# Sampled convolution on one core: tables with rows of 17, normalisation coefficients made in the masks, and new instruction orders on GpSimd, ScalarE and VectorE

## The chip, the core and the metric

The kernel runs on one core of a Trainium2 chip. The metric is the device time of one execution in microseconds (us). The engines are written as in the profile: PE is TensorE (PEld its weight loads), DVE is VectorE, ACT is ScalarE, POOL is GpSimd, SP is the engine that issues the DMAs. Each engine works through its own list of instructions in order, and they meet only at semaphores.

## The reference

The input has 8 samples of 32 channels of 32x32. It is normalised per channel (group norm with 32 groups of one channel), a 3x3 convolution makes 64 offset planes from it, and each channel is read again at its own grid plus those offsets, bilinearly; the input is added.

```python
offsets = conv(gn(x), W_off)                   # 8 x 64 x 32 x 32, read as (B*C, H*W, 2)
cy, cx = clip(grid + offsets, 0, 31)
y0, y1, x0, x1 = floor(cy), ceil(cy), floor(cx), ceil(cx)
fy, fx = cy - y0, cx - x0
v_t = v_lt + fy * (v_rt - v_lt)
v_b = v_lb + fy * (v_rb - v_lb)
out = x + v_t + fx * (v_b - v_t)
```

## The kernel before

The program is written out by hand: each engine has one list of instructions, and semaphores say what waits for what. A sample is handled as 128 partitions (two halves of the rows, two halves of the columns, 32 channels) of 16x16 points, so an instruction on a plane has 256 elements to a partition, on two planes 512, on three 768.

Offsets are small (under one pixel), so no gather is made. For each sample three difference tables are built from the input with its border: D (to the right neighbour), V (to the lower neighbour), both in one instruction by `both_ways` (`tables` on POOL), and M (the mixed difference) by `mixed_run` (`mixed_table` on POOL). Sample 0 has its tables made by DVE, samples 1 to 7 by POOL. ACT copies M one row on (`next_rows`). The sign of an offset then picks the table entry at the point or at its neighbour: `choose_x` overwrites three planes where the x offset is positive, `choose_y` two planes where the y offset is.

For each sample b the path is: `normalise` (ACT; DVE for sample 0), `zero_rows` (POOL clears the padding rows), the convolution (PE, 3 float32 matmuls), `signs` (ACT, L364, writes `pos`), `choose_x` (DVE, L461), `choose_y` (DVE, L467), `take_ox` (DVE, L479, products with the x offset), `add_vertical_and_both` (POOL, L301, adds for sample b and finishes those of b-1), `take_oy` (DVE, L483), and `finish` (DVE, L495), which adds the result to what `bases` (ACT, L356) put in PSUM. SP stores `res`. `finish` of a sample frees the one `base` bank for `bases` of the next sample. The convolution has five PSUM banks; from sample 5 on it waits until ACT has `save`d an earlier sample's offsets.

Beside this the kernel checks that no offset is above 1: `limit` on ACT (L381, over one or two samples, once for each sign, with a sum into `overs`) or `reduced` on DVE (L488, a maximum, for the samples in `REDUCED`). The sums are joined by DVE (L541), PE and DVE (L544), and SP reads the verdict; a slow exact path follows where it is true, which never runs on these inputs.

The statistics come for four samples at a time (two groups): DVE takes mean and variance (`stats`), POOL raises the variance to -1/2 and multiplies both numbers into a 0/1 mask (`masked_coefs`), a small matmul (`spread`) moves them to the partitions of the two layouts, and DVE copies them out and derives `shift` and `gain` (`shift_gain`, L443 and L445).

DVE's list sets the order of the sample loop:

```python
for b in range(B):
    x_chosen = choose_x(b)
    if b > 2:
        finish(b - 3)
    if b == 1:
        all_coefs(1)
        shift_gain(1)
    y_chosen = choose_y(b, x_chosen)
    if b > 0:
        take_oy(b - 1)
    take_ox(b, y_chosen)
```

Of the kernel before, what the change touches and what calls it, by code (L numbers as in the profile page):

```python
# [32 lines left out]
P = 128  # L33
# [6 lines left out]
ROW = J + 2  # L40
PLANE = ROW * R
TABLE = ROW * (R + 1)
M = 0
D = M + TABLE
# [21 lines left out]
def sampled_conv(nc, x, x_conv, x_point, w_conv, spread_map, grid, out):  # L66
    ctx = ExitStack()
    with ctx:  # L68
# [16 lines left out]
        mask = sb("mask", [P, GROUPS, PER_GROUP, 2])  # L85
        coef = sb("coef", [P, GROUPS, 2, PER_GROUP, 2])
        shift = sb("shift", [P, GROUPS, 2, PER_GROUP])
        gain = sb("gain", [P, GROUPS, PER_GROUP])
# [5 lines left out]
        xb = sb("xb", [P, B, R + 2, J + 2])  # L94
# [9 lines left out]
        overs = sb("overs", [P, len(IN_TURN) + len(REDUCED)])  # L104
# [9 lines left out]
        means = sb("means", [P, B])  # L114
# [28 lines left out]
        s_mv = sem("s_mv")  # L143
        s_std = sem("s_std")
# [3 lines left out]
        s_shift = sem("s_shift")  # L148
# [7 lines left out]
        s_next = sem("s_next")  # L156
# [28 lines left out]
        def blocks(b, first, step, count, row):  # L185

            return bass.AP(tab, b * SIZE + first, [[B * SIZE, P], [step, count], [row, R], [1, J]])

        def runs(b, first, step, count, length):

            return bass.AP(tab, b * SIZE + first, [[B * SIZE, P], [step, count], [1, length]])
# [4 lines left out]
        def _(sp):  # L196
# [25 lines left out]
            load_conv(2)  # L222

# [4 lines left out]
            for i in range(3, len(LOADS)):  # L228
                load_point(i)
                load_conv(i)  # L230
            for b in range(B):
                store(b)
# [28 lines left out]
        def _(pool):  # L261
# [435 lines left out]
```

## Time and profile before

| what | us |
|---|---|
| median of 3 runs (lowest, highest) | 47.09 (46.98, 47.56) |
| the profiled execution, its own time | 47.23 |
| its span, first to last instruction | 45.1 |
| DVE busy | 35.2 |
| PE busy | 31.0 |
| POOL busy | 27.0 |
| ACT busy | 26.8 |

The span is what the profile's clock covers; 2.1 us of the execution's own time lie around it. All times below are counted from the span's start. A busy share is a mean over the whole span, and the program has a loading part, a loop over the samples and a tail, in which different engines set the pace. In the timeline's rows an instruction's duration reaches a little past the start of the next one on its engine, so for a chain on one engine the distance from start to start is the number to add up.

### The profile page before, as it was taken

The page shows a single profiled execution, that of the slowest core. Times are in us where ns is not written, and L with a number is a line of the kernel's source. Part 1 is how long each engine was busy: PE and PEld are TensorE (multiplying, and loading weights), DVE is VectorE, ACT ScalarE, POOL GpSimd, SP SyncE. Part 2 cuts the span into 40 slices and gives each one's busy share as a digit, 9 for nine tenths or more (in the row PEclk, how much of TensorE's full clock was granted, in tenths as well). Part 3 has the DMA queues.
Part 4 walks back from the last instruction along what each step waited for, and adds up shares of the span by engine and source line. Part 5 has one row for each costly group of instructions (what it writes and reads, how often), then busy time and mean ns, then how long its engine had stood idle before and what let it go on. Part 6 is the DMA issues. An engine that isn't in the chain of part 4 may idle for free.

```text
span 45.1 us, 442 instructions
## 1 busy us (share of the span) xinstructions
PE 31.0 (69%) x74; PEld 11.6 (26%) x74; DVE 35.2 (78%) x69; ACT 26.8 (59%) x52; POOL 27.0 (60%) x43
## 2 busy tenths in 40 slices
PE   0999919899999999999997997997991000000010
PEld 0333314433435443424314314314310000000010
DVE  2307806899999999999999989988998099999020
ACT  3900000333698962997499399399099986339910
POOL 3000170499999993099999999999990820740000
PEclk9999999999999999999999999999999999755555
DMA  0298999999999600000003003003003000303420
GB/s 0 78 360 185 288 321 336 372 413 420 424 400 422 240 4 0 0 0 0 0 0 116 0 5 112 7 1 115 0 0 124 0 0 0 116 0 116 150 83 0
DMA packets 3458, 5.87 MB, mean 130 GB/s; under 512 B 384, under 2 KB 1920, under 8 KB 3456
## 3 DMA queue, kind: packets, MB, share of 16 engines
q1 hardware_dynamic: 3456, 5.86, 36.6%
q14 instruction: 2, 0.02, 0.1%
HBM read 4.81 MB, written 1.05 MB: 130 GB/s over the span
## 4 chain that ended last, share of the span: by engine, by line
DVE 37%; POOL 21%; issue 18%; DMA 7%; ACT 7%; ACTq 3%; PE 1%; SPq 1%; POOLq 0%; DVEq 0%
POOL tab L301 8%; POOL tab L253 8%; DMA xs<-x 7%; DVE tab L479 5%; DVE tab L461 5%; DVE tab L467 5%; ACT wx L381 5%; DVE bn L426 4%; DVE tab L258 3%; ACTq L68 3%; DVE res L495 3%; DVE largest L488 3%; POOL xc L271 2%; DVE tab L483 2%; DVE tab L253 2%
## 5 line engine op out<-in xcount | busy, mean ns | idle before, releaser
L630 PE MATMUL ps<-xc,wt 128*128 128x512 f32 x48 | 24.6, 653 | 1.0 <-POOL xc L271 0.8
L630 PEld LDWEIGHTS ps<-xc,wt 128*128 128x128 f32 x48 | 8.6, 189 | 15.7 <-issue 10.5
L253 POOL TENSOR_TENSOR tab<-xb 128x612 f32<-128x612 f32 x7 | 9.3, 1323 | 2.0 <-DMA xb<-x_point 2.0
L461 DVE COPY_PREDICATED tab<-pos,tab 128x768 f32<-128x768 uint32 x8 | 9.1, 1133 | 1.1 <-ACT pos L364 1.1
L342 ACT ACTIVATE xc<-xr,shift,coef 128x512 f32<-128x512 f32 x7 | 5.6, 811 | 6.7 <-DVE gain L445 6.4
L301 POOL TENSOR_TENSOR tab<-tab 128x512 f32<-128x512 f32 x6 | 7.3, 1219 | 3.0 <-DVE tab L479 3.0
L638 PE MATMUL base_bank<-ones,over 128*1 128x1 f32 x2 | 0.2, 163 | 9.4 <-DVE over L541 9.4
L467 DVE COPY_PREDICATED tab<-pos,tab 128x512 f32<-128x512 uint32 x8 | 6.5, 810 | 0.1
L348 ACT ACTIVATE tab<-tab 128x287 f32<-128x287 f32 x8 | 3.5, 440 | 4.8 <-POOL tab L258 3.5
L612 PE MATMUL ps<-warm 128*128 128x512 bf16 x16 | 5.5, 508 | 1.2 <-DVE warm L418 1.2
L381 ACT ACTIVATE wx<-ps,minus_limit 128x1024 f32<-128x1024 f32 (+1 forms) x6 | 5.7, 959 | 0.0
L364 ACT ACTIVATE pos<-ps 128x512 f32<-128x512 f32 x8 | 4.5, 566 | 1.9 <-PE ps L630 1.8
L479 DVE TENSOR_TENSOR tab<-ps,tab 128x512 f32<-128x512 f32 x8 | 5.5, 681 | 0.0
L356 ACT ACTIVATE base_bank<-xb,shift,gain 128x256 f32<-128x256 f32 x7 | 3.9, 562 | 2.0 <-DVE res L495 2.0
L258 POOL TENSOR_TENSOR tab<-tab 128x305 f32<-128x305 f32 x7 | 4.9, 693 | 0.3
L426 DVE BATCH_NORM_STATS2 bn<-xs 128x6 f32<-128x512 f32 x4 | 2.7, 684 | 2.1 <-DMA xs<-x 2.1
L483 DVE TENSOR_TENSOR tab<-ps,tab 128x256 f32<-128x256 f32 x8 | 3.3, 416 | 0.7 <-POOL tab L301 0.7
L495 DVE SCALAR_TENSOR_TENSOR res<-tab,coef,base_bank 128x256 f32<-128x256 f32 x7 | 3.3, 467 | 0.0
L277 POOL TENSOR_TENSOR mask<-spr,mv 128x4 f32<-128x4 f32 x2 | 0.4, 198 | 4.6 <-DVE mv L428 4.6
L612 PEld LDWEIGHTS ps<-warm 128*128 128x128 bf16 x16 | 1.9, 130 | 3.9 <-issue 2.2
L638 PEld LDWEIGHTS base_bank<-ones,over 128*1 128x1 f32 x2 | 0.1, 80 | 10.3 <-issue 10.3
L271 POOL TENSOR_TENSOR xc<-xc,spr 128x64 f32<-128x64 f32 x7 | 2.2, 327 | 0.0
(40 smaller groups left out, 21.8 us busy)
## 6 DMA issues: line engine op xcount, KB each, us to landing
xr<-x_conv SPq DMA_DIRECT2D x3, 512.0 KB, 7.5
xs<-x SPq DMA_DIRECT2D x4, 256.0 KB, 4.1
y<-res SPq DMA_DIRECT2D x8, 128.0 KB, 1.9
xb<-x_point SPq DMA_DIRECT2D x3, 324.0 KB, 6.7
xr<-x_conv SPq DMA_DIRECT2D x2, 256.0 KB, 4.2
xb<-x_point SPq DMA_DIRECT2D x2, 162.0 KB, 4.4
wt<-w_conv SPq DMA_DIRECT2D x1, 192.0 KB, 4.3
spr<-spread_map SPq DMA_DIRECT2D x1, 133.0 KB, 3.6
```

Source lines behind the costliest of these rows:

```text
L253: on.tensor_tensor(runs(b, D, V - D, 2, TABLE), there, here, ALU.subtract).then_inc(s_dif[b], 1)
L258: on.tensor_tensor(tab[:, b, M:M + TABLE - 1], v[:, 1:], v[:, :TABLE - 1], ALU.subtract).then_inc(s_dif[b], 1)
L301: nc.gpsimd.tensor_tensor(onto, onto, added, ALU.add).then_inc(s_adds, 1)
L342: nc.scalar.activation(xc[:, b, :, 1:W + 1], xr[:, b], ACT.Identity, bias=shift[:, g, 0, i:i + 1], scale=coef[:, g, 0, i, 1:]).then_inc(s_ ...
L381: nc.scalar.activation(over[:, side, b:b + n].rearrange("p b n -> p (b n)"), o.rearrange("p b y n -> p (b y n)"), ACT.Relu, bias=minus_lim ...
L426: done = mark(nc.vector.bn_stats(bn6[:, g, h, :], xs[:, g, h * HALF:(h + 1) * HALF]))
L461: return mark(nc.vector.copy_predicated(blocks(b, M, TABLE_STEP, 3, ROW), signs(b, 1).to_broadcast([P, 3, R, J]), blocks(b, M + 1, TABLE_S ...
L467: return mark(nc.vector.copy_predicated(blocks(b, M, V + 1 - M, 2, ROW), signs(b, 0).to_broadcast([P, 2, R, J]), blocks(b, M_NEXT, V + 1 + ...
L479: nc.vector.tensor_tensor(both, ox, both, ALU.mult).then_inc(s_prod, 1)
L495: return nc.vector.scalar_tensor_tensor(to, part[:, b], coef[:, g, 1, i, 1:], base_of(b), ALU.mult, ALU.add)
L612: nc.tensor.matmul(ps[:, 0].rearrange("p q n -> p (q n)"), warm[:, 0:P], warm[:], start=True, stop=True)
L630: ins = nc.tensor.matmul(ps[:, b % BANKS].rearrange("p q n -> p (q n)"), wt[:, dx, :], xc[:, b, :, dx:dx + W].rearrange("p r (j q) -> p q ...
```

## The change

Six things are done together.

- The tables get rows of 17 entries (`ROW`), which is what the 16 points and a right neighbour need, where they had rows of 18 as the input has. `both_ways` reads 2x18 rows of 17 out of rows of 18, with one extra row of the input; before it read two unbroken stretches of 306. Both write 612 elements. `mixed_run` makes 289 elements for 305, `next_rows` copies 272 for 287.
- The coefficients are finished in the masks: POOL only raises the variance to -1/2 (`power`), DVE writes three mask columns (`masked`: 1/std, -mean/std, and 1/std+1), and the matmul's result needs only a copy. `shift_gain` is gone. The scale and shift of ACT come from `coef` itself.
- The padding rows of sample 0 are cleared by one multiplication on DVE, where two memsets did it.
- POOL, ACT and DVE have their instructions in a new order, written out.
- The limit check of sample 7 moves from DVE (`reduced`) to ACT (two of 512 elements, right after its `signs`); sample 0 stays in `REDUCED`.
- SP's order is the same; the loads of `xb` have 342 elements for 324 to a sample.

```diff
-ROW = J + 2
+X_ROWS, X_ROW = R + 3, J + 2
+X_SIZE = X_ROWS * X_ROW
+ROW = J + 1
 PLANE = ROW * R
-TABLE = ROW * (R + 1)
+MIXED = ROW * (R + 1)
+TABLE = ROW * (R + 2)
...
-REDUCED = 0, 7
+AT_ONCE = 1, LAST
+REDUCED = (0,)
...
         def both_ways(on, b):
-            here = bass.AP(xb, at, [[B * ROW * (R + 2), P], [0, 2], [1, TABLE]])
-            there = bass.AP(xb, at + 1, [[B * ROW * (R + 2), P], [ROW - 1, 2], [1, TABLE]])
-            on.tensor_tensor(runs(b, D, V - D, 2, TABLE), there, here, ALU.subtract).then_inc(s_dif[b], 1)
+            here = bass.AP(xb, at, [[B * X_SIZE, P], [0, 2], [X_ROW, R + 2], [1, ROW]])
+            there = bass.AP(xb, at + 1, [[B * X_SIZE, P], [X_ROW - 1, 2], [X_ROW, R + 2], [1, ROW]])
+            on.tensor_tensor(blocks(b, D, V - D, 2, ROW, R + 2, ROW), there, here, ALU.subtract).then_inc(s_dif[b], 1)
...
-            def masked_coefs(g):
+            def power(g):
                 pool.wait_ge(s_mv, 2 * g + 2)
                 nc.gpsimd.tensor_tensor(std[:, g], mv[:, g, 1:], minus_half[:], ALU.pow).then_inc(s_std, 1)
...
+            def masked(g):
+                dve.wait_ge(s_spr, 16)
+                dve.wait_ge(s_mean, g + 1)
+                dve.wait_ge(s_std, g + 1)
+                nc.vector.tensor_scalar(mask[:, g, RSTD], own, std[:, g], None, ALU.mult).then_inc(s_mask, 1)
+                nc.vector.scalar_tensor_tensor(mask[:, g, SHIFT], own, std[:, g], minus_mean[:, g].to_broadcast([P, PER_GROUP]),
+                                               ALU.mult, ALU.mult).then_inc(s_mask, 1)
+                nc.vector.scalar_tensor_tensor(mask[:, g, GAIN], own, std[:, g], own, ALU.mult, ALU.add).then_inc(s_mask, 1)
...
-            def shift_gain(g):
...
+            x_chosen = choose_x(0)
+            masked(1)
+            y_chosen = choose_y(0, x_chosen)
+            take_ox(0, y_chosen)
+            reduced(0)
+            all_coefs(1)
+            x_chosen = choose_x(1)
...
+                y_chosen = choose_y(b, x_chosen)
+                if b == 2:
+                    finish(0)
+                take_oy(b - 1)
+                take_ox(b, y_chosen)
...
+                if b == LAST - 1:
+                    finish(LAST - 3)
             finish(LAST - 2)
...
+            limit_at_once(7, 0)
+            limit_at_once(7, 1)
+            bases(5)
+            bases(7)
+            limit(5, 2, 0)
+            bases(6)
+            limit(5, 2, 1)
```

Where the order moves, engine by engine. The first place is POOL in the sample loop. In the rows L301 (L297 after the change) is `add_vertical_and_both`, L271 (L276) `zero_rows`, L253 (L258) `tables`, L258 (L262) `mixed_table`; the semaphore of `zero_rows` names the sample. Before, from the addition of sample 1 on:

```order
L301 TENSOR_TENSOR tab<-tab 128x2x16x16 [waits s_prod,s_ver]
L271 TENSOR_TENSOR xc<-xc,spr 128x2x32 [waits s_norm4,s_spr]
L253 TENSOR_TENSOR tab<-xb 128x2x306 [waits s_xb3]
L258 TENSOR_TENSOR tab<-tab 128x305 [waits s_dif4]
L301 TENSOR_TENSOR tab<-tab 128x2x16x16 [waits s_prod,s_ver]
L271 TENSOR_TENSOR xc<-xc,spr 128x2x32 [waits s_norm5,s_spr]
```

After, up to the same addition of sample 1 and on to that of sample 3:

```order
L258 TENSOR_TENSOR tab<-xb 128x2x306 [waits s_xb3]
L262 TENSOR_TENSOR tab<-tab 128x289 [waits s_dif3]
L276 TENSOR_TENSOR xc<-xc,spr 128x2x32 [waits s_norm4,s_spr]
L297 TENSOR_TENSOR tab<-tab 128x2x16x16 [waits s_prod,s_ver]
L262 TENSOR_TENSOR tab<-tab 128x289 [waits s_dif4]
L258 TENSOR_TENSOR tab<-xb 128x2x306 [waits s_xb3]
L297 TENSOR_TENSOR tab<-tab 128x2x16x16 [waits s_prod,s_ver]
L276 TENSOR_TENSOR xc<-xc,spr 128x2x32 [waits s_norm5,s_spr]
L262 TENSOR_TENSOR tab<-tab 128x289 [waits s_dif5]
L276 TENSOR_TENSOR xc<-xc,spr 128x2x32 [waits s_norm6,s_spr]
L297 TENSOR_TENSOR tab<-tab 128x2x16x16 [waits s_prod,s_ver]
```

The tables of samples 4 and 5 and the padding rows of samples 4 and 6 stand one addition earlier than they did; those of the other samples keep their side of it.

The second place is DVE at the first two samples. L461 and L501 are `choose_x`, L467 and L507 `choose_y`, L438 and L484 the copy of the second group's coefficients. Before, samples 0 and 1:

```order
L461 COPY_PREDICATED tab<-pos,tab 128x3x16x16 [waits s_pos,s_next]
L467 COPY_PREDICATED tab<-pos,tab 128x2x16x16 [waits s_dve]
L479 TENSOR_TENSOR tab<-ps,tab 128x2x16x16 [waits s_dve]
L488 TENSOR_REDUCE largest<-ps 128x1
L461 COPY_PREDICATED tab<-pos,tab 128x3x16x16 [waits s_pos,s_next]
L438 COPY coef<-ps 128x16 [waits s_spread]
L443 SCALAR_TENSOR_TENSOR shift<-coef 128x8 [waits s_coef]
L445 TENSOR_SCALAR gain<-coef 128x4
L467 COPY_PREDICATED tab<-pos,tab 128x2x16x16 [waits s_dve]
```

After, the same stretch:

```order
L501 COPY_PREDICATED tab<-pos,tab 128x3x16x16 [waits s_pos,s_next0]
L473 TENSOR_SCALAR mask<-spr,std 128x4 [waits s_std,s_mean,s_spr]
L474 SCALAR_TENSOR_TENSOR mask<-spr,std,minus_mean 128x4
L476 SCALAR_TENSOR_TENSOR mask<-spr,std 128x4
L507 COPY_PREDICATED tab<-pos,tab 128x2x16x16 [waits s_dve]
L519 TENSOR_TENSOR tab<-ps,tab 128x2x16x16 [waits s_dve]
L528 TENSOR_REDUCE largest<-ps 128x1
L484 COPY coef<-ps 128x24 [waits s_spread]
L501 COPY_PREDICATED tab<-pos,tab 128x3x16x16 [waits s_pos,s_next1]
L507 COPY_PREDICATED tab<-pos,tab 128x2x16x16 [waits s_dve]
```

Three small instructions come between the two choices of sample 0, and two leave those of sample 1.

The third place is the end of ACT's list. L364 and L372 are `signs`, L381 and L396 `limit`, L356 and L363 `bases`. Before, from `signs` of sample 7:

```order
L364 ACTIVATE pos<-ps 128x512 [waits s_prod,s_conv]
L381 ACTIVATE wx,overs<-ps,minus_limit 128x1024 [waits s_const,s_ver]
L356 ACTIVATE base_bank<-xb,shift,gain 128x256 [waits s_res,s_shift]
L356 ACTIVATE last_base<-xb,shift,gain 128x256 [waits s_shift]
L356 ACTIVATE base_bank<-xb,shift,gain 128x256 [waits s_res,s_shift]
L381 ACTIVATE wx,overs<-ps,minus_limit 128x1024 [waits s_const,s_ver] x2
```

After:

```order
L372 ACTIVATE pos<-ps 128x512 [waits s_prod,s_conv]
L396 ACTIVATE wx,overs<-ps,minus_limit 128x512 [waits s_conv,s_const] x2
L363 ACTIVATE base_bank<-xb,coef 128x256 [waits s_res,s_coef]
L363 ACTIVATE last_base<-xb,coef 128x256 [waits s_coef]
L396 ACTIVATE wx,overs<-ps,minus_limit 128x1024 [waits s_ver,s_const]
L363 ACTIVATE base_bank<-xb,coef 128x256 [waits s_res,s_coef]
L396 ACTIVATE wx,overs<-ps,minus_limit 128x1024 [waits s_ver,s_const]
```

One of the two long checks now stands ahead of the last `bases`, and two short ones ahead of all three.

## Rows read from the trace of the kernel before

**Rows 1.** The page: busy time, share of the span and instructions of each engine.
```profile
PE 31.0 (69%) x74; PEld 11.6 (26%) x74; DVE 35.2 (78%) x69; ACT 26.8 (59%) x52; POOL 27.0 (60%) x43
```

**Rows 2.** The page: the chain that ended last, share of the span by engine.
```profile
DVE 37%; POOL 21%; issue 18%; DMA 7%; ACT 7%; ACTq 3%; PE 1%; SPq 1%; POOLq 0%; DVEq 0%
```

**Rows 3.** Timeline, POOL, one round of the loop: start, duration, instruction [idle before].
```profile
25.92 1.22 POOL L301 TENSOR_TENSOR tab<-tab 128x512 f32<-128x512 f32 x1
...
27.10 0.30 POOL L271 TENSOR_TENSOR xc<-xc,spr 128x64 f32<-128x64 f32 x1
...
27.35 1.24 POOL L253 TENSOR_TENSOR tab<-xb 128x612 f32<-128x612 f32 x1
...
28.67 0.70 POOL L258 TENSOR_TENSOR tab<-tab 128x305 f32<-128x305 f32 x1
...
29.32 1.22 POOL L301 TENSOR_TENSOR tab<-tab 128x512 f32<-128x512 f32 x1
```

**Rows 4.** Timeline, DVE, the round of sample 4 up to sample 5's choice.
```profile
24.71 1.13 DVE L461 COPY_PREDICATED tab<-pos,tab 128x768 f32<-128x768 uint32 x1
...
25.72 0.46 DVE L495 SCALAR_TENSOR_TENSOR res<-tab,coef,base_bank 128x256 f32<-128x256 f32 x1
...
26.11 0.82 DVE L467 COPY_PREDICATED tab<-pos,tab 128x512 f32<-128x512 uint32 x1
...
27.18 0.42 DVE L483 TENSOR_TENSOR tab<-ps,tab 128x256 f32<-128x256 f32 x1 [0.25 <-POOL tab L301]
...
28.11 1.13 DVE L461 COPY_PREDICATED tab<-pos,tab 128x768 f32<-128x768 uint32 x1
```

**Rows 5.** Timeline, DVE, the choices of samples 2, 3 and 7.
```profile
18.90 1.13 DVE L461 COPY_PREDICATED tab<-pos,tab 128x768 f32<-128x768 uint32 x1
...
20.07 0.80 DVE L467 COPY_PREDICATED tab<-pos,tab 128x512 f32<-128x512 uint32 x1
...
20.75 0.41 DVE L483 TENSOR_TENSOR tab<-ps,tab 128x256 f32<-128x256 f32 x1
...
21.68 1.14 DVE L461 COPY_PREDICATED tab<-pos,tab 128x768 f32<-128x768 uint32 x1
...
36.08 1.12 DVE L461 COPY_PREDICATED tab<-pos,tab 128x768 f32<-128x768 uint32 x1 [1.07 <-ACT pos L364]
```

**Rows 6.** Timeline, DVE and POOL, the coefficients, samples 0 and 1.
```profile
8.35 0.17 DVE L443 SCALAR_TENSOR_TENSOR shift<-coef 128x8 f32<-128x8 f32 x1
...
12.27 1.14 DVE L461 COPY_PREDICATED tab<-pos,tab 128x768 f32<-128x768 uint32 x1
...
12.84 0.55 POOL L281 TENSOR_TENSOR std<-mv,minus_half 128x1 f32<-128x1 f32 x1
...
13.45 0.81 DVE L467 COPY_PREDICATED tab<-pos,tab 128x512 f32<-128x512 uint32 x1
...
15.50 1.14 DVE L461 COPY_PREDICATED tab<-pos,tab 128x768 f32<-128x768 uint32 x1
...
16.59 0.69 POOL L258 TENSOR_TENSOR tab<-tab 128x305 f32<-128x305 f32 x1
...
16.71 0.59 DVE L443 SCALAR_TENSOR_TENSOR shift<-coef 128x8 f32<-128x8 f32 x1
...
17.30 0.80 DVE L467 COPY_PREDICATED tab<-pos,tab 128x512 f32<-128x512 uint32 x1
```

**Rows 7.** Timeline, DVE and ACT, the tail.
```profile
39.66 0.47 DVE L495 SCALAR_TENSOR_TENSOR res<-tab,coef,base_bank 128x256 f32<-128x256 f32 x1
...
40.22 0.57 ACT L356 ACTIVATE base_bank<-xb,shift,gain 128x256 f32<-128x256 f32 x1 [1.49 <-DVE res L495]
...
41.82 1.10 ACT L381 ACTIVATE wx<-ps,minus_limit 128x1024 f32<-128x1024 f32 x1
...
43.04 0.16 DVE L541 TENSOR_REDUCE over<-overs 128x1 f32<-128x10 f32 x1 [1.27 <-ACT wx L381]
```

**Rows 8.** Timeline, PE, the convolutions of samples 2 to 4, back to back.
```profile
14.61 9.18 PE L630 MATMUL ps<-xc,wt 128*128 128x512 f32 x18
```

More of the change, by code:

```diff
@@ L48 @@
 SIZE = V + TABLE
-RUN = PLANE - 1
+SHIFT, RSTD, GAIN = range(3)
+SCALARS = 3 * PER_GROUP
 BANKS = 5
@@ L84, in sampled_conv @@
         std = sb("std", [P, GROUPS, 1])
[L85 to L88, printed above, removed]
+        minus_mean = sb("minus_mean", [P, GROUPS, 1])
+        mask = sb("mask", [P, GROUPS, 3, PER_GROUP])
+        coef = sb("coef", [P, GROUPS, 2, 3, PER_GROUP])
         minus_half = sb("minus_half", [P, 1])
@@ L155, in sampled_conv @@
         s_off = sem("s_off")
-        s_next = sem("s_next")
+        s_next = [sem(f"s_next{b}") for b in range(B)]
         s_base = [sem(f"s_base{b}") for b in range(B)]
@@ L183, in offsets, with blocks @@
             return ps[:, b % BANKS, yx, :].rearrange("q (r j) -> q r j", j=J)
[L185 to L191, printed above, removed]
+        def blocks(b, first, step, count, row, rows=R, cols=J):
+            return bass.AP(tab, b * SIZE + first, [[B * SIZE, P], [step, count], [row, rows], [1, cols]])
         block = ctx.enter_context(nc.Block())
@@ L226, in store @@
                 sp.dma_start(out[:, b], res[:, b].rearrange("p r j -> p (r j)")).then_inc(s_out, 16)
[L228 to L232, printed above, removed]
+            store(0)
+            store(1)
+            store(2)
+            store(3)
+            store(4)
+            store(5)
+            store(6)
+            store(7)
             sp.wait_ge(s_far, 3)
@@ L311, in _ @@
             pool.wait_ge(s_const, 1)
-            masked_coefs(0)
+            power(0)
             tables(1)
@@ L368, in save, with limit @@
                 nc.scalar.activation(off[:, b], ps[:, b % BANKS], ACT.Copy).then_inc(s_off, 1)
-            def limit(b, n, side, now):
-                if b < SAVED and b < now:
+            def limit(b, n, side):
+                act.wait_ge(s_const, 2)
+                if b < SAVED:
                     act.wait_ge(s_off, b + n)
@@ L621, in _ @@
                 if b == 0:
[L622 removed]
+                    pe.wait_ge(s_xc, 1)
                 else:
                     pe.wait_ge(s_edge, b)
[L625 to L626 removed]
+                for g in range(GROUPS):
+                    for layout in range(2):
+                        if COEF_BANK[g][layout] == b:
+                            pe.wait_ge(s_coef, COEF_READ[g][layout])
                 if b >= BANKS:
```

230 lines of the change are left out of this document (124 added, 106 removed).

## The prediction

> **What bounds the kernel now.** I read the busy shares first: DVE leads with 35.2 us of a span of 45.1 [rows 1], and the chain that ended last gives DVE 37% and POOL 21% [rows 2]. A share says little here, so the second view is the timeline of the loop. One POOL round runs from one addition to the next without a gap: 1.18 us from the addition to the padding rows, 0.25 to the tables, 1.32 to the mixed table, 0.65 to the next addition, together 3.40 [rows 3]. In the same round DVE goes from choice to choice in the same 3.40, but it waits for POOL's addition on the way [rows 4]. Its own work is less: 1.01 from the choice in x to the finish, 0.39 to the choice in y, then 0.68 to the product with the y offset where nothing is waited for [rows 5] against 1.07 here, then 0.93 to the next choice: 3.01. A round without a finish is 2.78 (18.90 to 21.68; 1.17 of it from choice to choice) [rows 5]. So POOL paces the middle and DVE has 0.4 to spare in each round. From sample 2's choice to sample 7's it took 17.18 [rows 5], of which DVE's own work is 2.78 + 4 x 3.01 = 14.82; 2.36 is waiting, 1.07 of that in one wait for ACT's signs of sample 7 [rows 5].
>
> The third view is the tail. Sample 5 is finished at 39.66, ACT's last base waits for that, and two long limit checks follow it before the verdict at 43.04 [rows 7]. What starts with that base costs 2.82.
>
> **The change, part by part.** I make the sum against the profiled execution's own 47.23 (span 45.1), which is 0.14 above the median of the runs.
>
> *Start.* POOL loses two mask products, DVE gets three small ones; shift and gain go from DVE's list, and two memsets become one multiplication. Small DVE instructions take 0.17 where POOL is idle [rows 6]. I put the sum at zero, with up to 0.25 to be gained if the first tables start earlier, and leave sample 0's choice in x at 12.27 [rows 6].
>
> *Masks of the second group.* They now stand between sample 0's two choices. In the trace the power ends at 13.39 and the choice in y begins at 13.45 [rows 6], so nothing of the masks can hide there: three small instructions about 0.1 apart make the choice 0.25 later at least. They can cost more. The shift instruction, which reads two operands from SBUF, took 0.17 while POOL was idle and 0.59 while POOL ran a mixed table; it ended at 17.30, POOL's instruction at 17.28 [rows 6]. Two of the new masks also read two SBUF operands, and behind the power POOL has padding rows (0.30), a mixed table (0.70) and tables (1.24) in its list [rows 3]. I take one wait for the padding rows and one for the mixed table, 0.30 + 0.70, less the 0.1 that runs beside: 0.9 later. The ends are 0.25 and, with the tables as well, 2.1.
>
> By the Trainium skill, SBUF — State Buffer, "Who interferes with whom", a DVE instruction with two SBUF inputs and a GpSimd instruction that reads SBUF exclude each other for the whole of whichever began first. The 0.59 row agrees; taken strictly, each of the masks could lose the pair to the next POOL instruction, and the time would be the first rival's 45.3 where the waits that I took give 44.1.
>
> *Shift and gain of the second group* go. They held sample 1's choice in y back: 1.80 after its choice in x [rows 6], 1.17 where nothing stands between [rows 5]. That is 0.63 less; the copy that stays now stands ahead of the choice in x and costs 0.1. Sample 2's choice in x comes at 18.90 + 0.90 - 0.63 + 0.10 = 19.27.
>
> *The loop.* Tables 4 and 5 now come ahead of an addition, in time that POOL had idle, so the additions can start when DVE's products are ready. Then DVE's own work counts: sample 2's round has a finish behind the choice in y, 2.78 + 0.39 = 3.17; sample 3's none, 2.78; samples 4 and 5, 3.01 each; sample 6 two finishes, 3.40. Together 15.37, so sample 7's choice comes at 34.64 (36.08 before [rows 5]).
>
> Is POOL fast enough? The tightest stretch begins with the addition at the end of sample 3's products, 0.1 after sample 4's choice, at 25.3: that addition, tables and mixed table of 6, an addition, padding rows, tables and mixed table of 7, and an addition are 3 x 1.2 + 2 x (1.32 + 0.65) + 0.25 = 7.8 [rows 3], so 33.1. DVE needs it at sample 6's choice plus 1.01 + 0.39 + 0.68, that is 31.24 + 2.08 = 33.3. It holds by 0.2. PE needs 9.18 / 3 = 3.06 for a convolution [rows 8] against DVE's 3.07 for a round (15.37 / 5) and starts ahead, so it just keeps up.
>
> *Rows of 17.* The tables' instruction on POOL reads 36 short rows in place of two long stretches. Its price is bounded by rows: 1.24 for 612 elements as they are, and 1.22 for 512 in rows of 16, that is 2.38 ns for one, or 1.46 for 612 [rows 3]. I take half, 0.11 more, which the slack above covers (cost 0; at 1.46 some 0.2 is lost). It can't be cheaper: the same elements with more breaks. The mixed table gets 16 of 305 elements shorter, 0.03 of its 0.70, and ACT's copy likewise; both are hidden. The choices on DVE keep their elements; the trace has no row with another pitch, and I take no change, with 0.05 for each of 14 choices either way (0.7) as a width.
>
> *Tail.* The maximum of sample 7 leaves DVE, so sample 5 is finished 1.17 + 0.68 + 0.93 = 2.78 after sample 7's choice, from 37.42 (39.66 before [rows 7]). ACT takes it instead as two short checks, 0.7 each as an estimate between half of a long check's 1.10 [rows 7] and all of it. They start when the signs are done, at 34.64 the latest, and sample 7's product in x, which waits for them, comes no sooner than 34.64 + 1.85 = 36.5, so it loses nothing (they end at 36.0). With two bases of 0.55 ACT is at 37.15, the long check that was moved ahead ends at 38.25, and by then sample 5 is finished (37.9). So ACT's list, and no longer DVE's finish, sets the end: the base at 38.25, then 2.82 less one long check of 1.09, or 1.73, to the verdict at 39.98 (43.04 before [rows 7]).
>
> *Sum.* 43.04 - 39.98 = 3.06 from the span. 47.23 - 3.06 = 44.17; by the median's distance I write 44.1.
>
> **The rivals.**
>
> First, the masks alternate with POOL, each of the three behind one POOL instruction, the tables of sample 3 among them. For it speaks that the shift's row did end with POOL's instruction [rows 6]; against it, that three small instructions close together may pass in one go, which no row shows. By the upper end it is 1.2 dearer than what I took: 45.3.
>
> Second, POOL goes on pacing the loop, since tables and padding rows of sample 7 still follow the addition of sample 4 and the slack is only 0.2. Then the 17.18 stays, sample 7's choice comes at 19.27 + 17.18 = 36.45, and with the 5.34 from there to the verdict it ends at 41.79: 1.25 gained, 46.0. Against it: POOL was idle in the stretch where tables 4 now go.
>
> Third, the other side: rows of 17 make the tables on POOL much dearer. Seven of them stand in POOL's one list. The slack is used up at about 0.3 more each; beyond that each 0.1 costs 0.7. It is level with the kernel before at 0.3 + 3.06 / 7 = 0.74 more, and slower by 2% from 0.87 more, a table of 2.1 us. At 2.3 us it gives 47.2 - 3.06 + 7 x 0.76 = 49.5. For it: the pattern is new on POOL. Against: POOL's instruction on rows of 16 costs 2.38 ns an element, not 3.4 [rows 3].
>
> Fourth, the choices get dearer by the odd pitch. At 0.13 for each, 16 of them take 2.1, and the change is worth 2%: 46.2.
>
> **How the numbers follow.** The forecast, with its small widths, has 0.60: 44.1, from 43.3 to 44.9. The first rival has 0.14, the second 0.12, the third 0.06, the fourth 0.08. A range of 43.2 to 46.0 takes in the forecast with the masks' lower end (0.65 less) and the first two rivals, and leaves out the third, the fourth and their mixtures. Two per cent of 47.09, 0.94, is about what a measurement of this kernel can tell from no change. Faster by more than that (under 46.15): 0.60 + 0.14 + most of the second + a little of the fourth = 0.82. Within: 0.11. Slower: 0.07.
>
> **What would show it.** Right: in the loop DVE's choices stand about 3.0 apart and its waits for POOL's addition are gone; POOL has gaps ahead of its additions; the second group's masks end with POOL instructions, near 14.3; sample 7's choice starts near 34.6 without a wait; ACT runs from sample 7's signs to the end with no wait longer than 0.2, and the verdict comes near 40.0. Wrong: POOL without gaps and DVE waiting for L297; tables above 1.5 us; choices above 1.2 us; a choice that waits for ACT's signs or next rows, because ACT's list is now the fullest and a base that waits for a finish stands ahead of them.

## The result and the profile after

The changed kernel takes **43.48 us** (median of 4 runs, 43.14 to 43.79) beside 47.12 for the kernel before (46.98 to 47.56): a ratio of **0.919**, 95% interval 0.909 to 0.929. The forecast was 44.1, in a range of 43.2 to 46.0. The profiled execution's own time is 43.14 and its span 41.4, where they were 47.23 and 45.1. Ratios here and below leave out the executions in the chip's slower state (43.79 is one), so they differ a little from the quotients of the medians.

The page of the changed kernel: busy time by engine, the chain by engine, and the groups that the prediction priced (busy us, mean ns of one | idle before, releaser).

```profile
PE 30.0 (73%) x74; PEld 11.6 (28%) x74; DVE 34.3 (83%) x71; ACT 27.8 (67%) x56; POOL 25.8 (62%) x39
...
PE 45%; ACT 22%; DVE 9%; issue 8%; DMA 7%; ACTq 3%; POOL 1%; DVEq 0%; POOLq 0%
...
L258 POOL TENSOR_TENSOR tab<-xb 128x612 f32<-128x612 f32 x7 | 8.7, 1246 | 2.9 <-DMA xb<-x_point 2.8
...
L501 DVE COPY_PREDICATED tab<-pos,tab 128x768 f32<-128x768 uint32 x8 | 8.8, 1098 | 0.2
L297 POOL TENSOR_TENSOR tab<-tab 128x512 f32<-128x512 f32 x6 | 6.7, 1109 | 1.6 <-DVE tab L519 1.6
...
L507 DVE COPY_PREDICATED tab<-pos,tab 128x512 f32<-128x512 uint32 x8 | 6.2, 780 | 0.1
...
L262 POOL TENSOR_TENSOR tab<-tab 128x289 f32<-128x289 f32 x7 | 5.7, 808 | 0.2
...
L523 DVE TENSOR_TENSOR tab<-ps,tab 128x256 f32<-128x256 f32 x8 | 3.3, 417 | 0.0
```

The last of these groups, on the page of the kernel before:

```profile
L483 DVE TENSOR_TENSOR tab<-ps,tab 128x256 f32<-128x256 f32 x8 | 3.3, 416 | 0.7 <-POOL tab L301 0.7
```

Against [rows 1, 2]: DVE is busier by share (83% of a shorter span), and the chain of this execution has turned from DVE and POOL to PE. DVE's product with the y offset waited 0.7 in all for POOL's additions and waits no more. POOL still waits for DVE's products ahead of its additions (L297, 1.6), as it did before around the loop (3.0). The tables (L258) cost what they did on rows of 18 [rows 3]; the additions and DVE's choices got cheaper, the mixed table (L262) dearer although it is shorter.

Timeline of the changed kernel, DVE and POOL, the round of sample 4:

```profile
24.45 1.09 DVE L501 COPY_PREDICATED tab<-pos,tab 128x768 f32<-128x768 uint32 x1
24.67 1.11 POOL L297 TENSOR_TENSOR tab<-tab 128x512 f32<-128x512 f32 x1 [0.29 <-DVE tab L519]
...
25.73 1.24 POOL L258 TENSOR_TENSOR tab<-xb 128x612 f32<-128x612 f32 x1
...
26.46 0.41 DVE L523 TENSOR_TENSOR tab<-ps,tab 128x256 f32<-128x256 f32 x1
26.79 0.69 DVE L519 TENSOR_TENSOR tab<-ps,tab 128x512 f32<-128x512 f32 x1
...
27.39 1.11 DVE L501 COPY_PREDICATED tab<-pos,tab 128x768 f32<-128x768 uint32 x1
```

This answers to [rows 4]. The product with the y offset (L523) has no wait left, and the round is 2.94 from choice to choice where it was 3.40. POOL's addition began 0.22 after the choice and was done at 25.78, long before DVE needed it.

Timeline of the changed kernel, the tail: the choices in x of samples 2 and 7, ACT's bases and limit checks, the verdict.

```profile
18.57 1.09 DVE L501 COPY_PREDICATED tab<-pos,tab 128x768 f32<-128x768 uint32 x1
...
33.80 0.68 ACT L396 ACTIVATE wx<-ps,minus_limit 128x512 f32<-128x512 f32 x1
33.97 1.08 DVE L501 COPY_PREDICATED tab<-pos,tab 128x768 f32<-128x768 uint32 x1
...
36.67 0.47 DVE L535 SCALAR_TENSOR_TENSOR res<-tab,coef,base_bank 128x256 f32<-128x256 f32 x1
...
37.35 0.56 ACT L363 ACTIVATE base_bank<-xb,coef 128x256 f32<-128x256 f32 x1
...
37.84 1.10 ACT L396 ACTIVATE wx<-ps,minus_limit 128x1024 f32<-128x1024 f32 x1
...
39.07 0.17 DVE L593 TENSOR_REDUCE over<-overs 128x1 f32<-128x11 f32 x1 [0.17 <-ACT wx L396]
```

Sample 7's choice has lost the 1.07 of waiting for signs [rows 5], and the 1.49 and 1.27 that ACT and the verdict waited for in [rows 7] are gone but for 0.17. ACT works without a wait until the verdict, which comes 5.10 after the choice (43.04 - 36.08 = 6.96 before [rows 5, 7]). Put together: sample 2's choice comes 0.33 earlier than before, the way from there to sample 7's choice is 15.40 instead of 17.18, and the rest is 1.86 shorter: 3.97 at the verdict, 3.7 in the span.

What ends last begins on PE. Timeline of the changed kernel, PE and ACT, the convolutions of samples 2 to 7 and the signs of sample 5:

```profile
14.53 17.85 PE L684 MATMUL ps<-xc,wt 128*128 128x512 f32 x36
...
26.60 0.58 ACT L372 ACTIVATE pos<-ps 128x512 f32<-128x512 f32 x1 [0.79 <-PE ps L684]
```

From these signs on ACT's list runs to the verdict in 12.47. The changed kernel's second profile and five of the runs below take 12.45 to 12.51. So the end is set by when sample 5's signs can start. DVE's list is only some 0.3 shorter, which is what DVE waits for the signs of samples 6 and 7.

Timeline of the changed kernel, ACT, POOL and DVE at the masks:

```profile
12.64 0.55 POOL L281 TENSOR_TENSOR std<-mv,minus_half 128x1 f32<-128x1 f32 x1
12.68 1.52 ACT L349 ACTIVATE xc<-xr,coef 128x512 f32<-128x512 f32 x2 [0.26 <-DMA xr<-x_conv]
...
13.33 0.23 DVE L473 TENSOR_SCALAR mask<-spr,std 128x4 f32<-128x4 f32 x1
...
13.60 0.21 DVE L476 SCALAR_TENSOR_TENSOR mask<-spr,std 128x4 f32<-128x4 f32 x1
13.64 0.34 POOL L276 TENSOR_TENSOR xc<-xc,spr 128x64 f32<-128x64 f32 x1 [0.44 <-ACT xc L349]
13.73 0.78 DVE L507 COPY_PREDICATED tab<-pos,tab 128x512 f32<-128x512 uint32 x1
```

The three masks passed in 0.5, while POOL stood waiting 0.44 for ACT's normalised rows (L276 clears the padding rows in them). From the choice in x (12.18) to that in y it is 1.55, where it was 1.18 [rows 6]: 0.37 for the masks. I had taken 0.9. The experiments show that this depends on who comes first.

### The profile page after: what moved, and what is told of

Same layout as the page of the kernel before. It is cut to its first block, busy times and chain, and to the rows that moved or that the text cites. A ratio compares the mean times of both kernels' runs of the same rounds, so it can differ in the third digit from the quotient of the medians.

```text
span 41.4 us, 451 instructions
## 1 busy us (share of the span) xinstructions
PE 30.0 (73%) x74; PEld 11.6 (28%) x74; DVE 34.3 (83%) x71; ACT 27.8 (67%) x56; POOL 25.8 (62%) x39
## 4 chain that ended last, share of the span: by engine, by line
PE 45%; ACT 22%; DVE 9%; issue 8%; DMA 7%; ACTq 3%; POOL 1%; DVEq 0%; POOLq 0%
PE ps L684 43%; ACT wx L396 12%; DMA xs<-x 7%; ACT base_bank L363 5%; DVE bn L462 3%; ACTq L71 2%; ACT tab L355 2%; PE ps L658 2%; POOL std L281 1%; DVE xc L491 1%; ACT last_base L363 1%; ACT pos L372 1%; DVE xc L495 1%; DVE mask L473 1%; DVE mv L464 1%
## 5 line engine op out<-in xcount | busy, mean ns | idle before, releaser
L684 PE MATMUL ps<-xc,wt 128*128 128x512 f32 x48 | 23.8, 647 | 0.2 <-DVE xc L495 0.2
L258 POOL TENSOR_TENSOR tab<-xb 128x612 f32<-128x612 f32 x7 | 8.7, 1246 | 2.9 <-DMA xb<-x_point 2.8
L349 ACT ACTIVATE xc<-xr,coef 128x512 f32<-128x512 f32 x7 | 5.5, 809 | 6.3 <-DMA xr<-x_conv 6.3
L501 DVE COPY_PREDICATED tab<-pos,tab 128x768 f32<-128x768 uint32 x8 | 8.8, 1098 | 0.2
L297 POOL TENSOR_TENSOR tab<-tab 128x512 f32<-128x512 f32 x6 | 6.7, 1109 | 1.6 <-DVE tab L519 1.6
L396 ACT ACTIVATE wx<-ps,minus_limit 128x512 f32<-128x512 f32 (+1 forms) x8 | 7.1, 894 | 0.0
L507 DVE COPY_PREDICATED tab<-pos,tab 128x512 f32<-128x512 uint32 x8 | 6.2, 780 | 0.1
L372 ACT ACTIVATE pos<-ps 128x512 f32<-128x512 f32 x8 | 4.6, 577 | 2.2 <-PE ps L684 2.2
L262 POOL TENSOR_TENSOR tab<-tab 128x289 f32<-128x289 f32 x7 | 5.7, 808 | 0.2
L355 ACT ACTIVATE tab<-tab 128x272 f32<-128x272 f32 x8 | 3.4, 424 | 1.8 <-DVE tab L262 1.3
L281 POOL TENSOR_TENSOR std<-mv,minus_half 128x1 f32<-128x1 f32 x2 | 1.1, 554 | 4.5 <-DVE mv L466 4.5
L363 ACT ACTIVATE base_bank<-xb,coef 128x256 f32<-128x256 f32 x7 | 3.9, 562 | 0.0
L523 DVE TENSOR_TENSOR tab<-ps,tab 128x256 f32<-128x256 f32 x8 | 3.3, 417 | 0.0
L276 POOL TENSOR_TENSOR xc<-xc,spr 128x64 f32<-128x64 f32 x7 | 2.3, 330 | 0.4 <-ACT xc L349 0.4
```

What stands on the lines that cost most here:

```text
L258: on.tensor_tensor(blocks(b, D, V - D, 2, ROW, R + 2, ROW), there, here, ALU.subtract).then_inc(s_dif[b], 1)
L262: on.tensor_tensor(tab[:, b, M:M + MIXED], tab[:, b, D + ROW:D + ROW + MIXED], tab[:, b, D:D + MIXED], ALU.subtract).then_inc(s_dif[b], 1)
L297: nc.gpsimd.tensor_tensor(onto, onto, added, ALU.add).then_inc(s_adds, 1)
L349: nc.scalar.activation(xc[:, b, :, 1:W + 1], xr[:, b], ACT.Identity, bias=coef[:, g, 0, SHIFT, i:i + 1], scale=coef[:, g, 0, RSTD, i:i + 1 ...
L363: nc.scalar.activation(base_of(b), xb[:, b, 1:R + 1, 1:J + 1], ACT.Identity, bias=coef[:, g, 1, SHIFT, i:i + 1], scale=coef[:, g, 1, GAIN, ...
L372: nc.scalar.activation(pos[:, b % POS_BANKS].rearrange("p y n -> p (y n)"), o, ACT.Relu).then_inc(s_pos, 1)
```

## The experiments

All runs are set against the kernel before on the same chip (47.2 to 47.4 there). Three of them (two more POOL instructions, shift and gain put back, the longer table) are one execution each.

**POOL's old order in the changed kernel.** All tables of a sample come after one addition again, and sample 2's mixed table comes right behind the power:

```diff
+            mixed_table(2)
             zero_rows(2)
-            mixed_table(2)
...
-            zero_rows(3)
-            tables(4)
-            mixed_table(3)
-            zero_rows(4)
-            add_vertical_and_both(1)
...
+            for b in range(1, LAST):
+                add_vertical_and_both(b)
+                if b + 3 < B:
+                    zero_rows(b + 3)
+                    tables(b + 3)
+                    mixed_table(b + 3)
```

> The changed kernel with POOL's list in the order of before. Theory A, POOL's order freed the loop: DVE waits for the additions again, sample 7's choice comes 1.5 to 2.0 later, and the time is 45.0 to 45.8. Theory B, DVE and PE set the pace of the loop whatever POOL's order, since POOL's additions got cheaper: 43.9 at most.

Measured: 44.84 (44.76 to 44.96), ratio 0.948 [0.943, 0.953], against 0.919. Its timeline, POOL and DVE, one round:

```profile
28.60 1.09 DVE L489 COPY_PREDICATED tab<-pos,tab 128x768 f32<-128x768 uint32 x1
...
29.92 1.11 POOL L297 TENSOR_TENSOR tab<-tab 128x512 f32<-128x512 f32 x1
...
31.06 0.42 DVE L511 TENSOR_TENSOR tab<-ps,tab 128x256 f32<-128x256 f32 x1 [0.34 <-POOL tab L297]
...
32.00 1.09 DVE L489 COPY_PREDICATED tab<-pos,tab 128x768 f32<-128x768 uint32 x1
```

The wait of [rows 4] is back in three rounds (0.22, 0.34, 0.34) and the round is 3.40 again. POOL's order is worth 1.4 us inside the change, by theory A's mechanism, but not by it alone. From sample 2's choice (19.50) to sample 7's (35.80) it takes 16.30, 0.90 to 1.00 more than in the two profiles of the changed kernel (15.40 and 15.30). The rest is there at sample 2's choice already: the mixed table behind the power holds the first mask for 0.67, and the masks cost 1.17 (12.34 to 14.69).

**POOL's new order alone.** DVE and ACT have their order of before, and sample 7's maximum is back on DVE. The masks and the rows of 17 stay:

```diff
-REDUCED = (0,)
+REDUCED = 0, 7
...
-            signs(0)
-            next_rows(1)
...
+            for b in range(B):
+                signs(b)
...
+                for lump in {5: [(2, 1, 0)], 6: [(2, 1, 1), (3, 2, 0)], 7: [(3, 2, 1)]}.get(b, ()):
+                    limit(*lump)
```

> The changed kernel with the orders of DVE and ACT of before and sample 7's check on DVE again; POOL's new order, the masks and the rows of 17 stay. Theory A, loop and tail are separate gains: the loop keeps most of its gain (some 1.8) and the tail loses its own (the second long check behind the last base, 1.1, and sample 7's maximum, 0.6): 45.0 to 45.8. Theory B, POOL's order alone does it: 44.0 at most. Theory C, POOL's new order is worth nothing without those of ACT and DVE: 46.5 or more.

Measured: 45.96 (45.79 to 46.24), ratio 0.971 [0.966, 0.976]. Its timeline, ACT and DVE at sample 7's signs:

```profile
33.22 1.09 ACT L396 ACTIVATE wx<-ps,minus_limit 128x1024 f32<-128x1024 f32 x1
...
34.80 0.55 ACT L372 ACTIVATE pos<-ps 128x512 f32<-128x512 f32 x1
...
35.45 1.08 DVE L478 COPY_PREDICATED tab<-pos,tab 128x768 f32<-128x768 uint32 x1 [1.18 <-ACT pos L372]
```

Now DVE is early and waits 1.18 for signs that stand behind a long check and a base in ACT's list, the same wait as in [rows 5]; the verdict comes 6.90 after that choice, as it did before (6.96). So the orders on DVE and ACT are worth 2.5 us with POOL's in place. The tail is as theory A has it, the loop not: from sample 2's choice (18.99) to sample 7's it takes 16.46, only 0.72 under the 17.18 of before. The two prices, 1.4 and 2.5, make 3.9 beside the whole gain of 3.6, so the runs don't show that one order's gain hangs on the other's. In the loop either order alone leaves about 1 us of the 1.78 behind. The tail's 1.86 comes with DVE's and ACT's orders: with POOL's old order it takes 5.08 (35.80 to 40.88).

**Rows of 17 alone, in the kernel before.** With them the mixed table is made from neighbouring rows of D, 17 elements apart, as in the change; before it was made from neighbours in V, one element apart:

```diff
-ROW = J + 2
+ROW = J + 1
...
-            v = tab[:, b, V:V + TABLE]
-            on.tensor_tensor(tab[:, b, M:M + TABLE - 1], v[:, 1:], v[:, :TABLE - 1], ALU.subtract).then_inc(s_dif[b], 1)
+            on.tensor_tensor(tab[:, b, M:M + MIXED], tab[:, b, D + ROW:D + ROW + MIXED], tab[:, b, D:D + MIXED],
+                             ALU.subtract).then_inc(s_dif[b], 1)
```

> The kernel before with rows of 17 and nothing else of the change. Theory A, what the pitch saves in POOL's additions (0.11) its mixed table gives back (0.12), so POOL's round stays 3.4 and the time is within 0.3 of the kernel before. Theory B, the cheaper choices on DVE count in any order: 0.5 or more under the kernel before.

Measured: 47.49 (47.24 to 47.77, 10 runs), ratio 1.004 [1.001, 1.007]. A line of its page, and DVE in one round:

```profile
L304 POOL TENSOR_TENSOR tab<-tab 128x512 f32<-128x512 f32 x6 | 6.7, 1109 | 2.9 <-DVE tab L482 2.9
```

```profile
27.63 0.42 DVE L486 TENSOR_TENSOR tab<-ps,tab 128x256 f32<-128x256 f32 x1 [0.33 <-POOL tab L304]
```

The additions are as cheap as in the changed kernel (1.109), the choices too (1.087 and 0.776), yet nothing is won. POOL's round stays 3.40, since the mixed table takes back what the addition gives; the cheaper choices only make DVE's wait longer (0.33, where it was 0.25).

**The change with rows of 18.**

```diff
-ROW = J + 1
+ROW = J + 2
...
-TABLE = ROW * (R + 2)
+TABLE = ROW * (R + 1)
+RUN = PLANE - 1
```

> The changed kernel with the tables of before (rows of 18) and everything else as changed. Theory A, the new orders carry the gain: the additions on POOL go back to 1.22 us, the mixed table to 0.69, the choices on DVE to 1.13 and 0.81; eight samples of DVE work are some 0.5 longer, and the time is 43.8 to 44.3. Theory B, the gain comes from cheaper additions, that is from the pitch: POOL paces the loop again and the time is 45.0 or more.

Measured: 44.1 (43.63 to 44.26), ratio 0.930 [0.923, 0.936]. Two groups of its page:

```profile
L503 DVE COPY_PREDICATED tab<-pos,tab 128x768 f32<-128x768 uint32 x8 | 9.1, 1132 | 0.1
L299 POOL TENSOR_TENSOR tab<-tab 128x512 f32<-128x512 f32 x6 | 7.3, 1218 | 2.3 <-DVE tab L521 2.2
```

The prices of before return with the rows, DVE waits for no addition, and the kernel is some 0.5 slower than with rows of 17. The same pitch that is worth nothing where POOL paces the loop is worth about half a microsecond where DVE's own work does. The size is rough: the two intervals overlap a little, and the loop of this profile (19.37 to 34.86, 15.49) is 0.09 to 0.19 longer than the changed kernel's two.

**Sample 7's check on DVE again.** The two short checks leave ACT, the maximum returns to DVE behind sample 7's products:

```diff
-AT_ONCE = 1, LAST
-REDUCED = (0,)
+AT_ONCE = 1,
+REDUCED = 0, 7
...
+            reduced(LAST)
             finish(LAST - 2)
```

> The changed kernel with sample 7's check as a maximum on DVE again, and no short checks of it on ACT. Theory A, DVE and ACT end the tail together: DVE's last finishes come 0.6 later, the last base and long check with them, and the time is 43.9 to 44.2. Theory B, ACT's list alone sets the end: it is 1.3 shorter, and the time is 42.9 or less.

Measured: 43.72 (43.59 to 44.31), ratio 0.923 [0.919, 0.928]; some 0.2 us above the changed kernel's 0.919 [0.909, 0.929], not separable. Its profiled execution is the slowest of its five (44.31). There the verdict comes 5.58 after sample 7's choice, 0.48 later than in the changed kernel, near theory A's 0.6. So most of the tail's 1.86 doesn't come from where this check stands; whether it is worth 0.2 or 0.5 stays open.

**A third of the convolution taken away.** This kernel leaves out the third column of taps, so it computes less:

```diff
-                for dx in range(TAPS):
+                for dx in range(TAPS - 1):
```

> The changed kernel without the third column of the convolution's taps, so PE has two matmuls for a sample where it had three (the offsets, and the output with them, are other numbers; no other instruction changes). Theory A, DVE and ACT pace the loop and PE only keeps up: 42.9 to 43.6. Theory B, PE paces it, as its 43% of the chain that ended last says: 1.0 less in each of six rounds as far as DVE allows, 42.3 or less.

Measured: 42.79 (42.7 to 44.32), ratio 0.904 [0.900, 0.909]. Its chain by engine:

```profile
ACT 27%; POOL 18%; DMA 16%; SPq 11%; issue 11%; PE 7%; ACTq 3%; DVE 1%; POOLq 0%
```

PE's share of the chain is 7% where it was 45%, but the changed kernel itself, in the next run, has its convolutions at 8%, so that fall isn't this edit's. The time falls by 0.7, between the theories and nearer to A, and the way from sample 2's choice to sample 7's from 15.40 to 15.05. That is DVE's own work by this kernel's prices (below), so PE stands little above DVE; its 45% is no bound that, lifted, would give such a share back. Sample 5's signs start at 26.13 where it was 26.60, and from there ACT's list takes 12.51 to the verdict.

**The changed kernel again**, to see whether the masks always pass so quickly; there is no edit, and so no diff.

> The changed kernel itself once more, beside the three kernels that follow. Theory A, the masks of the second group meet POOL by chance of arrival: in its profile sample 0's choice in y starts either near 13.7 or near 14.5, and the time is 43.2 to 43.9. Theory B, the masks never meet POOL with these lists: near 13.7 again and the same time as in its first profile, 43.1 to 43.3.

Measured: 43.6 (43.03 to 44.16), ratio 0.917 [0.911, 0.923]; the profiled execution took 43.55. The chain by engine, on its page:

```profile
DVE 27%; PE 22%; ACT 22%; issue 13%; POOL 8%; ACTq 3%; DVEq 0%; POOLq 0%
```

Of PE's 22% here the convolutions are 8%, where they were 43% in the first profile, with no edit between. Its timeline at the masks:

```profile
12.33 1.51 ACT L349 ACTIVATE xc<-xr,coef 128x512 f32<-128x512 f32 x2
12.50 0.55 POOL L281 TENSOR_TENSOR std<-mv,minus_half 128x1 f32<-128x1 f32 x1
...
13.51 0.85 DVE L476 SCALAR_TENSOR_TENSOR mask<-spr,std 128x4 f32<-128x4 f32 x1
13.53 0.81 POOL L262 TENSOR_TENSOR tab<-tab 128x289 f32<-128x289 f32 x1
14.28 0.76 DVE L507 COPY_PREDICATED tab<-pos,tab 128x512 f32<-128x512 uint32 x1
```

The same lists give 14.28 here and 13.73 above. ACT's normalise started 0.17 ahead of the power here, 0.04 behind it there; so POOL could clear the padding rows sooner (13.28, not 13.64) and go on to its mixed table, and the third mask lasted as long as that did. From the choice in x (12.20) to that in y it is 2.08, or 0.90 for the masks, which is what I had predicted. The run with rows of 18 shows it too (12.42 to 14.47: 0.87); there ACT's normalise and the power started together, at 12.62.

**POOL waits for the masks.**

```diff
             power(1)
+            pool.wait_ge(s_mask, 6)
             zero_rows(2)
```

> POOL waits, after the second group's power, until the three masks are written, so none of its instructions can run beside them. Theory A, the third mask is held up by POOL's mixed table in most executions: each mask takes 0.25 at most, sample 0's choice in y starts near 13.8 every time, and the time is 0.2 to 0.6 under that of the changed kernel beside it. Theory B, the masks are not what differs between executions: the time is that of the changed kernel, or up to 0.2 more for POOL's wait.

Measured: 43.36 (43.2 to 43.59), ratio 0.917 [0.913, 0.921]. The masks take 0.23, 0.22 and 0.21, the choice in y is at 13.63, and the verdict at 39.15 (39.49 in the run just before). So where POOL can't come first the masks cost 0.20 (12.25 to 13.63); but the time can't be told from the changed kernel's. Its timeline says in part why: of the 0.65 won at the choice in y, 0.19 goes in a wait of sample 3's choice for signs. Sample 5's signs wait for PE till 26.70, 0.33 sooner than there, and ACT's list takes 12.45 from them to the verdict, so 0.34 of the 0.65 is left.

**The same, and a long check of sample 2 ahead of sample 5's signs**, so that the signs of samples 6 and 7 come earlier:

```diff
+            limit(2, 1, 0)
             signs(5)
             bases(2)
-            limit(2, 1, 0)
```

> As the kernel ahead of it, and ACT makes sample 2's first check before the signs of sample 5, in time in which it waited 0.8 for the convolution. Theory A, ACT's list is full from there to the end and sets the signs of samples 6 and 7 and the verdict: 0.2 to 0.5 less than the kernel ahead of it. Theory B, DVE alone sets the pace: no difference above 0.1.

Measured: 43.35 (43.02 to 44.32), ratio 0.916 [0.911, 0.921]; the verdict at 39.22. No difference in the time, as theory B has it. The trace shows the waits of samples 6 and 7 gone: from sample 3's choice (22.13) to sample 7's (34.13) it takes 12.00, where the run above took 12.24. ACT's list from sample 5's signs to the verdict is down to 12.22 too. But that is little, and in this execution the masks began 0.3 later.

**Two more POOL instructions in front of the masks** (one execution):

```diff
             power(1)
+            nc.gpsimd.tensor_tensor(spare[:, 0], spr[:, 0:N], spr[:, 0:N], ALU.add)
+            nc.gpsimd.tensor_tensor(spare[:, 1], spr[:, 0:N], spr[:, 0:N], ALU.add)
```

> The changed kernel with two more additions of 256 elements (0.64 each) on POOL right behind the second group's power, into a tile that nobody reads, so that POOL is surely busy when the three masks come. Theory A, each mask can lose its turn to the next POOL instruction: the third mask ends with the second extra addition or with the padding rows behind it, and sample 0's choice in y starts at 14.4 to 14.9. Theory B, the masks wait once and then pass together: 14.2 at most. Theory C, they don't wait: 13.7.

Measured: 43.94. Its timeline, the masks and the two additions:

```profile
13.13 0.60 POOL L315 TENSOR_TENSOR spare<-spr 128x256 f32<-128x256 f32 x1
13.28 0.48 DVE L476 TENSOR_SCALAR mask<-spr,std 128x4 f32<-128x4 f32 x1
13.68 0.65 DVE L477 SCALAR_TENSOR_TENSOR mask<-spr,std,minus_mean 128x4 f32<-128x4 f32 x1
13.70 0.60 POOL L316 TENSOR_TENSOR spare<-spr 128x256 f32<-128x256 f32 x1
```

Sample 0's choice in y starts at 14.50, as theory A has it. The engines take turns: each mask ends within 0.05 of one POOL instruction's end (13.73, 14.30), and the third follows the padding rows to 14.55. Also the first mask is held, which is an operation with one scalar operand and not a product of two tensors.

**Shift and gain put back** between sample 1's two choices (one execution):

```diff
             x_chosen = choose_x(1)
+            dve.wait_ge(s_coef, 3)
+            nc.vector.scalar_tensor_tensor(spare[:, 0:2], coef[:, 1, :, SHIFT], -1.0, coef[:, 1, :, RSTD], ALU.mult, ALU.mult)
+            nc.vector.tensor_scalar(spare[:, 2], coef[:, 1, 1, RSTD], 1.0, None, ALU.add)
```

> The changed kernel with a shift and a gain instruction of the second group again between sample 1's two choices, into a tile that nobody reads. Theory A, the shift with its two SBUF operands waits for POOL's tables of sample 4, which run just then: 0.8 to 1.2 for the shift, and sample 1's choice in y starts 1.9 to 2.4 after its choice in x (1.13 in the changed kernel). Theory B, it costs its own 0.17 and little more: 1.2 to 1.4.

Measured: 44.41. Its timeline:

```profile
17.11 1.24 POOL L259 TENSOR_TENSOR tab<-xb 128x612 f32<-128x612 f32 x1
...
17.78 0.60 DVE L562 SCALAR_TENSOR_TENSOR spare<-coef 128x8 f32<-128x8 f32 x1
```

The shift again ends with POOL's instruction (18.38 and 18.35), here the tables, of which it met the second half. From the choice in x to that in y it is 1.58, against 1.13 without: 0.45, between the two theories, since the price is what is left of POOL's instruction at that moment.

**A table longer by one element**, to see whether the dearer mixed table is a matter of where operands begin (one execution):

```diff
-SIZE = V + TABLE
+SIZE = V + TABLE + 1
```

> The changed kernel with one spare element between the tables of two samples, so the tables of odd samples start 4 bytes off those of even ones against multiples of 8. Theory A, the price of POOL's mixed table (0.81 for 289 elements, 0.69 before for 305) and of the additions hangs on where the operands lie against such multiples: the durations alternate between samples. Theory B, it hangs on the distance between the operands, which stays: all 0.81.

The mixed tables stay at 0.79 to 0.82 in every sample, the additions at 1.10 to 1.12: no alternation from sample to sample. That rules out theory A; that the price hangs on the distance, as theory B has it, isn't shown by this. Measured: 46.14, for another reason. Its timeline at the masks:

```profile
12.59 1.52 ACT L349 ACTIVATE xc<-xr,coef 128x512 f32<-128x512 f32 x2
12.86 0.55 POOL L281 TENSOR_TENSOR std<-mv,minus_half 128x1 f32<-128x1 f32 x1
...
14.55 1.28 DVE L476 SCALAR_TENSOR_TENSOR mask<-spr,std 128x4 f32<-128x4 f32 x1
14.56 1.24 POOL L258 TENSOR_TENSOR tab<-xb 128x612 f32<-128x612 f32 x1
15.75 0.76 DVE L507 COPY_PREDICATED tab<-pos,tab 128x512 f32<-128x512 uint32 x1
```

Here ACT's normalise was 0.27 ahead of the power, and all three masks lost a turn: one to the padding rows, one to the mixed table, one to the tables. From the choice in x (12.27) to that in y it is 3.48, or 2.30 for the masks. That is the first rival in full, with the same lists on the engines. The matmul that spreads the coefficients waits for the masks, PE's convolutions of samples 2 to 7 start at 16.35 where it was 14.53, and sample 2's choice waits 1.07 for signs; the verdict comes at 42.07, 3.00 later. I take the order of arrival, not the element more, as the cause; one execution doesn't prove it.

## Why the prediction came out as it did

The main mechanism held: POOL paced the loop, the new order on POOL took DVE's wait away, and the loop fell to DVE's own work but for 0.3. Sample 2's choice to sample 7's was put at 15.37 and is 15.40; from there to the verdict 5.34 and 5.10, set by ACT's list as forecast. Removing either half of the orders brings back a wait that the prediction named: for POOL's additions, or for sample 7's signs. The runs are 1.4 and 2.5 us slower, of which the loop is 0.9 and 1.1 in the profiles. The forecast for the verdict, 39.98, was still 0.91 late, from sample 2's choice (0.70) and the tail (0.24). By step:

- **Masks, the term mis-sized for the profiled execution.** I added 0.9; there it was 0.37, near the lower end. The waiting is real: 0.90 in the changed kernel's second profile, 0.87 with rows of 18, 2.30 in one experiment. What the step lacked is that it's no fixed price: it hangs on whether ACT's rows let POOL go on before DVE's masks come. ACT's normalise began 0.04 after the power in the first profile; in the other three it began 0.17 before the power, together with it, and 0.27 before it. By the Trainium skill, SBUF — State Buffer, "Who interferes with whom", a DVE instruction with two SBUF inputs and a GpSimd instruction that reads SBUF shut each other out for the whole of whichever began first. The runs agree, up to the strict form: 13.51 + 0.85 = 14.36 beside POOL's 14.34, 14.55 + 1.28 = 15.83 beside 15.80. Who began first can't be read from the recorded starts: those of the held masks are 0.01 to 0.02 ahead of POOL's.
- **Shift and gain** go as counted (1.13 from choice to choice; 1.17 was taken).
- **Rows of 17, the wrong price in all but the cost.** The tables were put 0.11 dearer and are 0.01 dearer at most (1.246; the low end was 1.24). I said that the choices wouldn't change: they are 0.03 cheaper each (1.133 to 1.098 in x, 0.810 to 0.780 in y). The additions on POOL, which I left at 1.2, became 0.11 cheaper, and the mixed table, which I made 0.03 cheaper, 0.11 dearer. On POOL the two cancel; on DVE it makes some 0.06 a round, over eight samples about the 0.5 that rows of 18 lose.
- **The loop's sum was right by luck, two errors that cancel.** Five rounds with choices cheaper by 0.06 would be 15.07. The rest is 0.3 of waiting for the signs of samples 6 and 7, which end at 30.35 and 33.87, 0.1 ahead of those choices. I had taken no wait. Two runs show the sum without it: 15.05 with the shorter convolution, and 12.00 for the last four rounds with check 2 earlier, where my 12.20 with four pairs of cheaper choices (0.24) is 11.96.
- **PE just keeps up**, as said: its convolutions run without a gap from 14.53, and with a third less to do on PE the time falls by no more than 0.7. Still sample 5's signs wait for PE, and the end follows from them.
- **Tail.** ACT from the signs to the end without a wait, as said; the bases and checks overlap a little more than I counted (0.24). That check 7 had to leave DVE is not shown: back there it costs some 0.2 in the medians, within the noise, and 0.48 in one profile.
- **POOL's slack** in the tight stretch was put at 0.2 and is 0.13: from the addition at 24.67 POOL works without a gap, the addition that DVE needs in sample 6's round ends at 31.24 + 1.11 = 32.35, and DVE's product starts at 32.48. POOL's waits, 0.29 and 1.27, lie ahead of this stretch and behind it. So DVE, POOL, and PE with ACT behind it are within some 0.3 of each other, which fits that taking work from one of them gave so little: 0.7 from PE, nothing to be told from ACT ahead of sample 5's signs.

The masks' arrival would explain the changed kernel's spread from 43.0 to 44.2, but the kernel without that chance is not separable from it in time, so this stays open. Nothing that was run and computes the whole beats the changed kernel by more than the intervals.

## What to carry to other kernels

Read a loop's pace as the larger of two rounds, one engine's own work and the other's unbroken list, before pricing a cheaper instruction: the cheaper rows were worth nothing where POOL set the pace and 0.5 us where DVE did. An order that frees one engine shows the next wait in line, so orders of several engines are changed together (in the loop 0.72 came from POOL's order without those of DVE and ACT, 1.78 from all). Put small DVE instructions where POOL stands still, or give them a place at which POOL waits: a 0.2 us mask can cost as much as what is left of the POOL instruction that it meets. And a chain's shares come from one execution: take a second profile before building on them.

## What the runs showed of the hardware

- A DVE instruction on 4 or 8 columns that reads SBUF can last to the end of POOL's instruction: 0.85, 0.60, 1.28 where it is 0.2. A copy of 24 columns out of PSUM took its 0.17 in the middle of POOL's tables where POOL waited for the masks (15.64, tables 14.81 to 16.05). Several in a row alternate with POOL's queue and don't pass together (13.28, 13.68 and 14.25 against 13.13, 13.70 and 14.27). The wait stands in the duration, not as idle time.
- POOL's subtraction with operands one row of 17 apart takes 0.81 for 289 elements, with operands one element apart 0.69 for 305. Its additions on blocks 16 wide fell from 1.22 to 1.11 when the pitch went from 18 to 17, and DVE's choices by 3 to 4%. A shift of the whole table by one element changed none of it. The cause wasn't found; the distance between operands is only a candidate.
- A chain with 45% PE gave back 0.7 us of 43.5 when a third of PE's work went. In two executions of that kernel the convolutions had 43% and 8% of the chain, with times of 43.14 and 43.55.
